# Nonlocal attention and the second MoE's dispatch joined in one block, with all weights split behind the attention

### What does this kernel compute?

```python
m1 = softmax(einsum('bnc,bcm->bnm', theta1, phi1), axis=2)     # n = 4096, m = 1024
m2 = einsum('bnm,bmc->bnc', m1, gi1)                            # c = 128
m3 = m2.reshape(B, c, H, W)
x  = x + conv1x1(m3, wz_w, wz_b)
t  = to_tokens(x)                                               # 4096 tokens of 256
xf = (t - mean(t)) / sqrt(var(t) + 1e-5)
gate_logits = xf @ Wg + bg                                      # 8 experts
top_w, top_i = top_k(gate_logits, 2)
top_w = softmax(top_w)
for e in range(8):                                              # W1 256 x 1024, W2 1024 x 256
    t = t + weight_of(e) * (gelu(xf @ W1[e] + b1[e]) @ W2[e] + b2[e])
```

### What was edited?

One block, `nonlocal_and_dispatch`, replaces `nonlocal_attention` and MoE 1's call of `dispatch`. The loops are unrolled: 32 rounds and 7 ticks. Dispatch goes by groups of 4 tiles and follows the attention by 4 to 11 rounds. The inverse root of the variance is computed on VectorE with three Newton steps. The bias of the convolution goes into the projection as two one-row matmuls; multiplying by 1/den moved to ScalarE. No weights are split in the rounds: W1 and W2, 32 parts of 512 KB in three buffers, are split by ScalarE (high) and VectorE (low) from tick 33 on. W2's halves share memory with the attention's operands. MoE 0 still calls `dispatch`.

```diff
-def nonlocal_attention(nc, qh, ql, kh, kl, gh, gl, zw, zb_dram, ident32, tok, stats, w1_dram, w1):
+def nonlocal_and_dispatch(nc, qh, ql, kh, kl, gh, gl, zw, zb, prob, pth, ptl, tok, stats, consts, gate_dram, gate_bias_dram,
+                          w1_dram, b1_dram, w2_dram, w1, w2, b1t, weights, tile_expert, tile_row, tile_code, sorted_dram,
+                          ident32, ident16):
...
+    TG = 4
+    NGR = NT // TG
+    RING = 12
...
+        TICKS = range(NT + 7)
+        due = lambda r, i: (r - i) // TG if (r - i) % TG == 0 and 0 <= (r - i) // TG < NGR else None
+        NW1 = E_N * KB
+        NW = NW1 + E_N * NF * D // WF
...
+        parts_before = lambda r: min(NW, max(0, 2 * (r - NT))) if r < NT + 6 else NW
...
+            for i in range(NW):
+                if i >= 3:
+                    sp.wait_ge(w_split, i - 2)
+                sp.dma_start(weights_at(i), weights_from(i)).then_inc(w_in[i % 3], 16)
...
+            def scales(g):
+                c = in_group(g)
+                y, bits = rstd[:, c], rstd[:, c].bitcast(I32)
+                dve.wait_ge(gathered, TG * (g + 1))
+                link(dve.tensor_scalar(var[:, :], mv[:, c, 1], LN_T_EPS, None, ALU.add))
+                link(dve.tensor_scalar(shifted[:, :], var[:, :].bitcast(I32), 1, None, ALU.logical_shift_right))
+                link(dve.tensor_scalar(bits, shifted[:, :], -1.0, ROOT_MAGIC, ALU.mult, ALU.add))
+                link(dve.tensor_scalar(var[:, :], var[:, :], -0.5, None, ALU.mult))
+                for i in range(3):
+                    link(dve.tensor_tensor(newton[:, :], y, y, ALU.mult))
+                    link(dve.tensor_tensor(newton[:, :], newton[:, :], var[:, :], ALU.mult))
+                    link(dve.scalar_tensor_tensor(out=y, in0=newton[:, :], scalar=1.5, in1=y, op0=ALU.add, op1=ALU.mult))
+                dve.scalar_tensor_tensor(out=shift[:, c], in0=mv[:, c, 0], scalar=-1.0, in1=y, op0=ALU.mult,
+                                         op1=ALU.mult).then_inc(scaled, 1)
...
+            def weights_low(i):
+                dve.wait_ge(w_high, i + 1)
+                dve.scalar_tensor_tensor(out=weights_to(1, i), in0=weights_at(i), scalar=W_SCALE, in1=weights_to(0, i),
+                                         op0=ALU.mult, op1=ALU.subtract).then_inc(w_split, 1)
...
+            for r in TICKS:
+                if r + LOOKED < NT:
+                    maxima(r + LOOKED)
+                if r < NT:
+                    add(r)
+                g = due(r, 10)
+                if g is not None:
+                    places(g)
+                g = due(r, 6)
+                if g is not None:
+                    prepare(TG * g)
+                g = due(r, 7)
+                if g is not None:
+                    prepare(TG * g + 2)
+                    prepare(TG * g + 3)
+                g = due(r, 8)
+                if g is not None:
+                    first_choice(g)
+                if r < NT:
+                    gather(r)
+                if r + 2 < NT:
+                    low(r + 2)
+                if r + 1 < NT:
+                    invert(r + 1)
+                g = due(r, 4)
+                if g is not None:
+                    scales(g)
+                g = due(r, 6)
+                if g is not None:
+                    prepare(TG * g + 1)
+                g = due(r, 9)
+                if g is not None:
+                    second_choice(g)
+                for i in range(parts_before(r - 1), parts_before(r)):
+                    weights_low(i)
+            marks["gap"] = link(dve.tensor_tensor(gap[:, :], best[:, 1, :], best[:, 0, :], ALU.subtract))
+            tables()
+            shares()
+            dve.wait_ge(w_split, NW)
...
+            def image(r):
+                act.wait_ge(o_ready, r + 1)
+                act.wait_ge(rec_ready, r + 1)
+                if r >= 2:
+                    act.wait_ge(halves_ready, r - 1)
+                act.activation(m3[r % 2][:, :], outp, ACT.Copy, scale=rec[r % 4][:, 0:1]).then_inc(m3_ready, 1)
...
+            def times_g(r):
+                pe.wait_ge(lo_ready, r + 1)
+                if r:
+                    pe.wait_ge(added, r)
...
+            def project(r):
+                pe.wait_ge(halves_ready, r + 1)
+                pe.matmul(proj, m3h[r % 2][:, :], zw[0], start=True, stop=False)
+                pe.matmul(proj, m3h[r % 2][:, :], zw[1], start=False, stop=False)
+                pe.matmul(proj, m3l[r % 2][:, :], zw[0], start=False, stop=False)
+                pe.matmul(proj, ones[0:1, :], zb[0], start=False, stop=False)
+                pe.matmul(proj, ones[0:1, :], zb[1], start=False, stop=True).then_inc(z_ready, 1)
...
+            for r in range(NT + 11):
+                if r < NT:
+                    split(r)
+                t = r - 11
+                if t >= 0:
+                    send(t)
```

More of the change, by code:

```diff
@@ L1904, in nonlocal_attention @@
-        turned = ps("turned", [P, M_KEYS])
-        outp = ps("outp", [P, 512])
-        proj = ps("proj", [P, 512])
+        WF = KB * F // 2
+        staged = [sb(f"staged{j}", [P, WF]) for j in range(3)]
+        mv = sb("mv", [P, NT, 2])
+        var = sb("var", [P, TG])
+        shifted = sb("shifted", [P, TG], I32)
+        rstd = sb("rstd", [P, NT])
+        shift = sb("shift", [P, NT])
+        newton = sb("newton", [P, TG])
+        gate = sb("gate", [P, KB, E_N])
+        gates = sb("gates", [P, 2, KB, E_N], F16)
@@ new lines, in nonlocal_and_dispatch @@
+        bias = sb("bias", [P, E_N])
+        b1n = sb("b1n", [E_N * NF, P])
+        xn = [sb(f"xn{u}", [P, D]) for u in range(NX)]
+        xt = [sb(f"xt{u}", [P, 2 * KB, P], F16) for u in range(2)]
+        rows = sb("rows", [P, RING, RW])
+        halves = rows[:, :, :].bitcast(F16)
+        tails = rows[:, :, D:RW]
+        val = sb("val", [P, TG, E_N])
+        tmp = sb("tmp", [P, TG, E_N])
+        hot = sb("hot", [P, TOP, TG, E_N])
+        masks = [sb(f"masks{u}", [P, 1 + TG, E_N], F16) for u in range(2)]
@@ new lines, in nonlocal_and_dispatch @@
+        prod = sb("prod", [P, TOP, TG, E_N])
+        best = sb("best", [P, TOP, NT])
+        gap = sb("gap", [P, NT])
+        code = sb("code", [P, TOP, TG])
+        place = sb("place", [P, TOP, TG])
+        slots = [sb(f"slots{u}", [P, TOP, TG], I32) for u in range(2)]
+        cnt = sb("cnt", [P, E_N])
+        over = sb("over", [P, E_N, S // ET])
+        stops = [sb(f"stops{u}", [P, E_N]) for u in range(2)]
+        tiles = sb("tiles", [P, E_N])
+        past = sb("past", [P, MAXT, E_N])
@@ new lines, in nonlocal_and_dispatch @@
+        owner = sb("owner", [P, MAXT])
+        begin = sb("begin", [P, MAXT])
+        score = [ctx.enter_context(nc.psum_tensor(f"nd_score{u}", [P, M_KEYS], F32)) for u in range(2)]
+        turned = ctx.enter_context(nc.psum_tensor("nd_turned", [P, M_KEYS], F32))
+        both = ps("both")
+        small = ps("small")
+        outp = both[:, 0:C1]
+        proj = both[:, C1:C1 + D]
+        px = small[:, 0:2 * KB * P // 2].bitcast(F16).rearrange("p (q c) -> p q c", c=P)
+        pl = small[:, 256:256 + TG * E_N].rearrange("p (t e) -> p t e", e=E_N)
@@ L1907, in nonlocal_attention @@
+        ranks = lambda t: small[:, 288 + t * E_N:288 + TG * E_N].rearrange("p (t e) -> p t e", e=E_N)
+        pt = small[:, 320:320 + E_N]
+        pb = small[:, 384:384 + E_N * NF]
         s_ready = sem("s_ready")
@@ L1913, in nonlocal_attention @@
         o_ready = sem("o_ready")
[L1914 removed]
+        rec_ready = sem("rec_ready")
         m3_ready = sem("m3_ready")
         half_ready = sem("half_ready")
[L1917 removed]
+        halves_ready = sem("halves_ready")
         z_ready = sem("z_ready")
         added = sem("added")
[L1920 to L1930 removed]
+        counted = sem("counted")
@@ new lines, in nonlocal_and_dispatch @@
+        gathered = sem("gathered")
+        scaled = sem("scaled")
+        gate_in = sem("gate_in")
+        b_in = sem("b_in")
+        b_turned = sem("b_turned")
+        xn_ready = sem("xn_ready")
+        row_high = sem("row_high")
+        row_ready = sem("row_ready")
+        row_turned = sem("row_turned")
+        xt_ready = sem("xt_ready")
+        multiplied = sem("multiplied")
+        step = sem("step")
+        tail_ready = sem("tail_ready")
+        ranked = sem("ranked")
+        totalled = sem("totalled")
@@ new lines, in nonlocal_and_dispatch, with _ @@
+        parts_before = lambda r: min(NW, max(0, 2 * (r - NT))) if r < NT + 6 else NW
+        marks = {}
+        @block.sync
+        def _(sp):
+            with nc.allow_non_contiguous_dma(reason="the gate's few weights"):
+                src = gate_dram.rearrange("(k p) e -> p k e", p=P)
+                for k in range(KB):
+                    sp.dma_start(gate[:, k, :], src[:, k, :]).then_inc(gate_in, 16)
+            sp.dma_start(bias[:, :], gate_bias_dram.partition_broadcast(P)).then_inc(gate_in, 16)
```

(206 more changed lines are left out.)

341 lines of the change are left out of this document (189 added, 152 removed).

### What did one profiled run look like?

How to read it: one execution, slowest core, us unless ns; L and a number is a source line. 1 busy time by engine, 2 the same in 40 slices (tenths; PEclk the granted TensorE clock), 3 DMA queues, 4 the chain that set the end, 5 groups by cost and what they waited for, 6 DMA issues and landing times. The chain is left out here.

```text
span 2486.6 us, 83832 instructions
## 1 busy us (share of the span) xinstructions
PE 2013.1 (81%) x28694; PEld 1524.8 (61%) x28695; DVE 2064.1 (83%) x3713; ACT 1731.9 (70%) x2708; POOL 609.6 (25%) x604
## 2 busy tenths in 40 slices
PE   6749999999999999999986218856896229999994
PEld 4327666666666666666664106643684129999992
DVE  5779999999999999999997646759697457777775
ACT  5569999999999999999984415537687335555551
POOL 3431111111111111111110553430364532222220
PEclk9869999999999999999997559986897559999996
DMA  2013323232323232323232243442122341111116
GB/s 81 1 36 87 85 76 90 71 92 70 91 71 90 71 90 71 90 72 89 73 87 82 86 133 108 113 136 83 45 67 85 111 133 54 48 47 47 51 44 209
DMA packets 285209, 202.98 MB, mean 82 GB/s; under 512 B 153395, under 2 KB 259846, under 8 KB 284870
## 3 DMA queue, kind: packets, MB, share of 16 engines
q1 hardware_dynamic: 271168, 163.57, 23.4%
q0 software_dynamic: 12960, 35.73, 3.9%
q10 hardware_dynamic: 998, 2.62, 0.3%
HBM read 68.98 MB, written 108.60 MB: 71 GB/s over the span
## 5 line engine op out<-in xcount | busy, mean ns | idle before, releaser
L595 DVE TENSOR_TENSOR plow<-prob 128x1024 f16<-128x1024 f32 (+1 forms) x1024 | 1128.1, 1173 | 4.8 <-ACT prob L506 4.8
L506 ACT ACTIVATE prob<-scores 128x1024 f32<-128x1024 f32 x1024 | 998.9, 1026 | 91.5 <-PE scores L638 63.9
L658 PEld LDWEIGHTS outp<-vs,prob 128*128 128x128 bf16 x7680 | 516.3, 98 | 278.1 <-issue 216.0
L658 PE MATMUL outp<-vs,prob 128*128 (+1 forms) x7680 | 604.3, 193 | 27.3 <-DVE plow L595 16.5
L638 PE MATMUL scores<-qT,kT 128*128 (+1 forms) x2048 | 611.7, 380 | 7.6 <-DMA kT<-shift_rows 2.7
L660 PE MATMUL outp<-vs,plow 128*128 (+1 forms) x7680 | 601.7, 193 | 0.0
L660 PEld LDWEIGHTS outp<-vs,plow 128*128 128x128 f16 x7680 | 503.3, 97 | 59.8 <-issue 0.5
L448 POOL TENSOR_TENSOR osum<-osb 128x128 f32<-128x128 f32 x64 | 85.9, 1342 | 968.4 <-DVE rec L600 968.4
L1347 PE MATMUL m1eph<-m1exT,m1ew1c 128*128 128x128 f16 x3408 | 203.5, 220 | 0.3 <-ACT m1exT L1384 0.3
L1347 PEld LDWEIGHTS m1eph<-m1exT,m1ew1c 128*128 128x128 f16 x3408 | 194.6, 98 | 1.0 <-ACT m1exT L1384 0.5
L1394 ACT ACTIVATE m1ehf<-m1eph,m1eb1c 128x128 f32<-128x128 f32 x568 | 177.6, 364 | 20.2 <-issue 2.7
(11 more groups left out here) (393 smaller groups left out, 3335.6 us busy)
## 6 DMA issues: line engine op xcount, KB each, us to landing
sorted_rows<-zero SPq DMA_DIRECT2D x128, 522.0 KB, 5.0
staged<-qk SPq DMA_DIRECT2D x73, 128.0 KB, 2.3
m0exr<-sorted_rows SPq DMA_DIRECT2D x71, 130.5 KB
m1exr<-sorted_rows SPq DMA_DIRECT2D x71, 130.5 KB, 2.1
ls_got<-expert_rows SPq DMA_DIRECT2D x8, 1024.0 KB, 5.7
na_staged<-in_L_ffn_W_dram SPq DMA_DIRECT2D x16, 512.0 KB, 3.7
m1dstg<-in_L_ffn_W_dram SPq DMA_DIRECT2D x16, 512.0 KB
m1cgot<-expert_rows SPq DMA_DIRECT2D x8, 1024.0 KB
```

The source lines that it names most:

```text
L506: act.activation(prob[g % PBUF][:, :], scores[g % 2][:, :], ACT.Exp, scale=1.0 / (QK_SCALE * QK_SCALE)).then_inc(prob_ready, 1)
L595: dve.tensor_tensor(l[:, 0:n], p[:, 0:n], high(p)[:, 0:n], ALU.subtract).then_inc(low_ready, 1)
L658: pe.matmul(to, high(prob[g % PBUF])[:, cols], v, start=(g == 0 and i == 0 and j == 0), stop=False, skip_group_check=True)
```

### How fast was the old version?

| | us |
|---|---|
| time, median of 3 runs | 2491.49 |
| lowest and highest | 2491.28, 2492.03 |
| the profiled execution, its own time | 2488.38 |
| its span in the trace | 2486.6 |

### What was expected?

The prediction took VectorE to bound the attention rounds at about 6.0 us: 70 us more in the rounds plus 82 us behind them minus 138 us taken away gave +14 us, 2505 us, with 2480 to 2530 us in 8 of 10 cases.

### What happened to the run time?

The edit cost 1.4% of the run time.

The joined kernel took 2525.31 us (median of six runs, 2521.7 to 2530.05) against 2491.34 us for the kernel before (six runs, 2487.22 to 2492.03). The ratio is 1.0142, 95% interval 1.0126 to 1.0158: 34 us slower. The profiled execution took 2528.78 us, its span is 2527.0 us.

What follows compares the result with a forecast made beforehand.

Steps and rivals of the forecast that it cites:

- the side right: Whole kernel: the forecast leaned to slower, chance 0.62, against faster 0.25 and within 0.2% 0.13.
- VectorE becomes the limit and a round takes about 6.0 us: Attention rounds: VectorE's 3.5 us a round plus 2.3 us of dispatch work lift a round from about 3.75 us.
- the forecast 70: Attention rounds: 32 rounds at about 6.0 us were to cost 70 us more than before.
- the 2.3 forecast: VectorE in the rounds: dispatch's row operations and small dependent operations were estimated at 2.3 us a round.
- The forecast's worry about small operations: VectorE: some 30 dependent small operations per four tiles; like ones took 0.23 us and 0.04 us idle each.
- what lies behind the attention: Stretch after the last round: weight loop about 68 us, one tick before it, tables about 10 us, together 82 us.
- The three parts that were loaded ahead: Weight loop behind the attention: 32 parts at 2.35 us, three loaded ahead, so about 68 us.
- the tick ahead of the first part: Behind the attention: one tick before the weight parts, put at about 4 us within the 82.
- The tables: Behind the attention: expert tables, now after the last weight part, were put at about 10 us.
- The sum of what was taken away: Old kernel's stretch behind the attention, dispatch and last weight split: about 138 us, subtracted in the forecast.
- The rival that did not come: Rounds of 5.2 us (+46) and weight parts every 2.0 us (78 behind): -14 us, 2477 us; faster had chance 0.25.
- the expected gain of the join: Between attention and MoE 1's experts: the change takes away the serial dispatch, within about 138 us behind the attention.

### Why the forecast had the side right and the size wrong

**What made it slower.** The attention's rounds went from 3.70 to 6.29 us each, 80.1 us over 31 rounds, while everything behind them shrank by only 43.3 us. With all dispatch work taken out of the rounds again they still took 5.61 us each, 173.9 us, which is 59 us more than before: three quarters of the loss in the rounds is there without any of the dispatch work. Its main cause is a ring of waits, which runs through the in-order lists of four engines from one round to the next: projection, transpose of the softmax scores, their split into a high half and a low half, reciprocal, scaling of the output, its split, next projection, 5.60 us by the trace. In the kernel before transpose and product stood ahead of the projection, and TensorE was busy in all of the 100 us from 1780 to 1880. No run puts that order back. The two one-row matmuls for the bias make up about 0.4 us of the ring's 5.60. The shares don't add up like prices: with the ring cut to 4.54 us, the 31 rounds with dispatch in them became only 2.2 us shorter.

**The step that failed: "VectorE becomes the limit and a round takes about 6.0 us".** The length was near (6.29 us, 80 us in place of the forecast 70), but by luck: the reason holds for some rounds only. VectorE's busy time rose from 3.35 to 4.83 us a round, by 1.5 us and not by the 2.3 forecast, and over all rounds it was busy in 149.8 of 195.3 us. The sum itself was loose: 30 small operations at 0.27 us for four tiles, with two row operations of 0.28 and 0.43 us, are 2.7 us a round and not 2.3, 3.5 and 2.3 are 5.8 and not 6.0, and 223 matmuls at 41 a round give 3.68 us and not 3.75. VectorE's work was spread evenly over the rounds, and the loop from round to round was put at nothing.

The runs show two things in its place. First, the ring: moving the reciprocal and the scaling of the output ahead in their lists took the rounds without dispatch from 5.6 to 4.54 us. Second, with dispatch in the rounds VectorE and TensorE wait for each other in turn. The same new order left 31 rounds at 192.7 us. In 12 of the joined kernel's 27 rounds with dispatch VectorE had no wait and was the limit, up to 7.3 us where the inverse root stands; in the others it waited up to 2.8 us. Leaving out nine small dependent operations of VectorE for each four tiles, 1.76 us, took 16.8 us off the reordered kernel's rounds (192.7 to 175.9). TensorE's wait for the add that VectorE reached late fell with them from 2.4 to 0.6 us. About 4 of the 16.8 us came in rounds whose granted clock rose from 0.72 to 1.00.

The forecast's worry about small operations was right in kind: a 4-column operation took 0.16 us and started 0.20 us after the one before it, a 1024-column one 1.22 us, so 256 times the columns took under 8 times the time.

The Trainium skill, "VectorE: DVE Perf Modes", section "The TRN2 errata", says that a fixed cost falls on every VectorE and ScalarE instruction that reads SBUF, so that many small tiles pay it many times; the 0.16 us of a 4-column operation, where a 256th of 1.22 us would be 0.005, agree in kind. The Trainium skill, "PSUM — Partial Sum Buffer", section "PSUM bank collisions raise a hardware error", asks for semaphores by bank, at the finest by a quadrant of one, and not by address, where two engines touch one bank; the block keeps to that with the semaphore behind which TensorE stood 2.4 us in the reordered kernel, and no run here shows what happens without it.

**A term that was mis-sized: what lies behind the attention.** It is the largest part of the miss: the rounds cost 10 us more than forecast, this term 12, and what was taken away was 3 us less. It was put at 82 us from the last round to the end of the experts' tables and shares, and took 94.4 (1976.65 to 2071.04). The pace of a weight part was right on the average, 2.35 us. But all 32 cost it, 75.05 us and not 68. The three parts that were loaded ahead saved nothing: the first eleven steps from part to part took 2.40 us on the average, and in ScalarE's and VectorE's lists work of the last dispatch groups stands between these parts. And the tick ahead of the first part took 12.0 us, not about 4, with TensorE busy in 1.8 of them: gate, inverse root and sorting of the last groups are one chain over TensorE, ScalarE and VectorE, and ScalarE has its last copy of that chain ahead of the first weight part. The tables took 7.4 us and not 10. The sum of what was taken away, 138 us, was near: 135.0 in the trace.

**The rival that did not come.** The strongest case for a faster kernel was a round of 5.2 us and a weight part every 2.0 us. Even with no dispatch in it the round took 5.6, and with the small chain cut and the better order 5.67. The weight parts came every 2.22 us in the last 16 steps, when the row writes into the sorted buffer were over, and every 2.40 us in the first eleven.

**Where the expected gain of the join went.** Weights behind the attention cost 37 us that used to be hidden: with the first weights' split put back into the rounds, the stretch behind fell by 36.9 us. But in the joined block those copies stand in the ring, and the rounds gave back 33.7 us (6.29 to 7.37), so that this kernel took 2522.5 us, hardly less than 2525.3. With the better order as well the copies cost rounds without dispatch nothing (4.54 us), and rounds with dispatch still 0.8 us each; that kernel took 2509.6 us, still 18 us above the kernel before.

### What carries over to other kernels?

When work is put into a pipelined loop, look for the ring that leads from one round to the next through the lists of all engines, before adding up busy times: with the first weights' copies back in the rounds ScalarE was busy in only 131.8 of 228.6 us, and yet each round without dispatch grew by 0.6 us, as the copies stood ahead of a link of that ring. While TensorE is full, as in the kernel before, the waits of the other engines are covered; after a reordering they must be counted anew, in a round that holds none of the added work. A busy share over all rounds also hides the rounds in which one engine is the limit, so read them one by one. Here attention output and projection lie in one PSUM bank, and the semaphore that guards it makes TensorE wait until VectorE has read the projection: VectorE's small dependent operations became 2.4 us of TensorE's wait. Whether a bank of its own would free the two was not run.

### What did the runs show of the hardware that was not expected?

TensorE's granted clock in the rounds did not follow its busy share. It was 1.00 in the kernel before from 1780 to 1880 us, where TensorE was busy all 100 us, and 0.91 in the joined kernel's rounds, busy in 162.0 of 195.3 us. But with dispatch taken out of the rounds it was 0.98, busy in only 136.2 of 173.9 us.

What a lower clock costs can be read in the reordered kernel, in five rounds with the same work, those behind the inverse root from the second group on, each with a wait of TensorE of 2.4 us near its start. Three of them had a granted clock of 0.72, a mixture of 1.2 and 2.4 GHz, and took 6.12 to 6.19 us; two had 1.00 and took 5.27 and 5.26 us. So the lower clock goes with 0.9 us more in such a round, and VectorE waited 0.8 to 0.9 us for the scores in the slower ones and not at all in the others. In the joined kernel all six rounds of this kind stood at 0.59 to 0.82. Why the clock fell in some and not in others is not shown.

Weight parts of 512 KB through three buffers came every 2.35 us (75.05 us for 32), at 231 GB/s and a DMA share of 0.75 over the stretch. The row writes into the sorted buffer ran beside the first ones: the first eleven steps took 2.40 us each, and the last 16, behind the last row write, 2.22. With 16 parts left, 2.31 us each came off the end.
